# Gelu experts: first-layer weights copied to a fixed place by VectorE, products that give units as rows, a ring of result buffers

### What does this kernel compute?

```
gates = softmax(x_flat @ Wg + bg)
topk_g, topk_i = top_k(gates, 2)
combine = zeros((n, 8)).at[arange(n)[:, None], topk_i].add(topk_g)
h = einsum('nd,edf->enf', x_flat, W1) + b1[:, None, :]
h = gelu(h, approximate=False)
y = einsum('enf,efd->end', h, W2) + b2[:, None, :]
out = einsum('ne,end->nd', combine, y)
```

### What does the change do?

`Places` gets a ring: `results` has 12 buffers for the 23 tiles, and ScalarE waits for the DMA of tile j-12 before it writes the result of tile j (this holds for both mixtures of experts). In `gelu_experts`, VectorE reads the tiles' experts into registers too, and copies the first-layer weights of each tile's expert to one of two fixed places (`weights`). The first layer takes these weights as the stationary operand and lets the turned rows stream by, so that its output has units as rows, in the form that the second layer needs; `turn_hidden` and the copies after it go. TensorE's order becomes: first layer of j+1, rows of j+2, second layer of j.

```diff
@@ -1590,6 +1590,8 @@
 
         class Places:
 
+            RING = 12
+
             def __init__(self, name, there):
                 self.k = {n: sem(f"{name}_{n}") for n in ("chosen", "rank", "slots", "tiles", "places", "staged", "staged2", "targets")}
                 self.there = there
@@ -1609,7 +1611,7 @@
                 self.done, self.expertf = local(name + "_done", [P, SLOTS, E]), local(name + "_expertf", [P, SLOTS])
                 self.expert = local(name + "_expert", [P, SLOTS], U32)
                 self.rows = local(name + "_rows", [P, SLOTS, ROW])
-                self.results = local(name + "_results", [P, SLOTS, D])
+                self.results = local(name + "_results", [P, self.RING, D])
                 self.staged = local(name + "_staged", [P, 2 * TILES, ROW])
                 self.back = self.staged[:].rearrange("p i d -> p (i d)")[:, 0:2 * TILES * D].rearrange("p (i d) -> p i d", d=D)
                 self.targets = local(name + "_targets", [P, SLOTS], U32)
@@ -1627,10 +1629,14 @@
                                      skip_group_check=True)
                 last.then_inc(self.k["rank"], 1)
 
+            def expert_of_tile(self, eng, j):
+
+                return eng.value_load(self.expert[0:1, j:j + 1], min_val=0, max_val=E - 1)
+
             def experts_of_tiles(self, pe):
 
                 pe.wait_ge(self.k["tiles"], 1)
-                return [pe.value_load(self.expert[0:1, j:j + 1], min_val=0, max_val=E - 1) for j in range(SLOTS)]
+                return [self.expert_of_tile(pe, j) for j in range(SLOTS)]
 
             def constants(self, dve):
 
@@ -1709,7 +1715,12 @@
                         pool.wait_ge(self.k["targets"], self.groups.index(j) + 1)
                     pool.wait_ge(copied, j + 1)
                     pool.indirect_dma_start(results_there, bass.IndirectOffsetOnAxis(ap=self.targets[:, j:j + 1], axis=0),
-                                            self.results[:, j], None).then_inc(self.given[j], 16)
+                                            self.results[:, j % self.RING], None).then_inc(self.given[j], 16)
+
+            def result_free(self, eng, j):
+
+                if j >= self.RING:
+                    eng.wait_ge(self.given[j - self.RING], 16)
 
             def all_sent(self, eng):
 
@@ -1744,16 +1755,16 @@
 
         def gelu_experts():
             k = {n: sem("moe_" + n) for n in ("ones", "gx", "gt", "gtc", "bias", "biased", "sum",
-                                              "rows_turned", "rows_copied", "hid", "gelu", "hid_turned", "hid_copied", "y",
+                                              "rows_turned", "rows_copied", "hid", "gelu", "weights", "y",
                                               "y_copied")}
             places = Places("moe_p", rows_there[0])
             choice = Gates("moe_g", moe_g, "moe_g", E, "moe")
             rows, results, back = places.rows, places.results, places.back
             turned = local("moe_turned", [KB, 2, 2, P])
-            hidden = local("moe_hidden", [P, 2, FF])
-            hidden_turned = local("moe_hidden_turned", [P, 2, FC, P])
+            hidden = local("moe_hidden", [P, 2, FC, P])
+            weights = local("moe_weights", [KB, 2, 2, FF])
             RB, TB, YB = 6, 4, 7
-            HALF = FF // 2
+            FH = FC // 2
             with nc.Block() as block:
                 @block.sync
                 def _(sp):
@@ -1776,7 +1787,6 @@
                         last = pe.transpose(PS[0:E, t // 4, (t % 4) * P:(t % 4 + 1) * P], G[:, t, 0:E], ident[:])
                     last.then_inc(k["gt"], 1)
                     of_tile = places.experts_of_tiles(pe)
-                    pe.wait_ge(in_w1, E * 16)
                     pe.wait_ge(in_w2, E * 16)
                     pe.wait_ge(k["gtc"], 2)
                     for i in (10, 15):
@@ -1798,29 +1808,20 @@
                             return
                         pe.wait_ge(k["rows_copied"], j + 1)
                         at_least(pe, k["gelu"], 2 * (j - 1))
-                        for b in range(2):
+                        pe.wait_ge(k["weights"], j + 1)
+                        for f in range(FC):
                             for c in range(2):
-                                last = pe.matmul(PS[:, 2 * (j % 2) + b, 0:HALF], turned[:, j % 2, c, :],
-                                                 W1[:, bass.ds(of_tile[j], 1), c, b * HALF:(b + 1) * HALF],
+                                last = pe.matmul(PS[:, 2 * (j % 2) + f // FH, (f % FH) * P:(f % FH + 1) * P],
+                                                 weights[:, j % 2, c, f * P:(f + 1) * P], turned[:, j % 2, c, :],
                                                  start=(c == 0), stop=(c == 1))
-                            last.then_inc(k["hid"], 1)
-
-                    def turn_hidden(j):
+                            if f % FH == FH - 1:
+                                last.then_inc(k["hid"], 1)
+
+                    def second_layer(j):
                         pe.wait_ge(k["gelu"], 2 * j + 2)
-                        at_least(pe, k["hid_copied"], 2 * j)
-                        for f in range(FC):
-                            last = pe.transpose(PS[:, 5 + f // 3, (f % 3) * P:(f % 3 + 1) * P], hidden[:, j % 2, f * P:(f + 1) * P],
-                                                ident[:])
-                            if f % 3 == 2:
-                                last.then_inc(k["hid_turned"], 1)
-
-                    def second_layer(j):
-                        if j < 0:
-                            return
-                        pe.wait_ge(k["hid_copied"], 2 * j + 2)
                         at_least(pe, k["y_copied"], j)
                         for f in range(FC):
-                            last = pe.matmul(PS[:, YB, 0:D], hidden_turned[:, j % 2, f, :],
+                            last = pe.matmul(PS[:, YB, 0:D], hidden[:, j % 2, f, :],
                                              W2[:, bass.ds(of_tile[j], 1), f, :], start=(f == 0), stop=(f == FC - 1))
                         last.then_inc(k["y"], 1)
 
@@ -1830,9 +1831,7 @@
                     for j in range(SLOTS):
                         first_layer(j + 1)
                         turn_rows(j + 2)
-                        second_layer(j - 1)
-                        turn_hidden(j)
-                    second_layer(SLOTS - 1)
+                        second_layer(j)
                     for t in range(TILES):
                         last = pe.matmul(PS[:, t // 2, (t % 2) * D:(t % 2 + 1) * D], GT[:, t * P:(t + 1) * P], moe_b2[:],
                                          start=True, stop=True)
@@ -1849,17 +1848,19 @@
                     def gelu(j):
                         if j >= SLOTS:
                             return
-                        at_least(act, k["hid_turned"], 2 * (j - 1))
+                        at_least(act, k["y"], j - 1)
                         for b in range(2):
                             act.wait_ge(k["hid"], 2 * j + b + 1)
-                            act.activation(hidden[:, j % 2, b * HALF:(b + 1) * HALF], PS[:, 2 * (j % 2) + b, 0:HALF],
+                            act.activation(hidden[:, j % 2, b * FH:(b + 1) * FH, :],
+                                           PS[:, 2 * (j % 2) + b, 0:FH * P].rearrange("p (f n) -> p f n", f=FH),
                                            ACT.Gelu).then_inc(k["gelu"], 1)
 
                     def result(j):
                         if j < 0:
                             return
                         act.wait_ge(k["y"], j + 1)
-                        act.activation(results[:, j], PS[:, YB, 0:D], ACT.Copy).then_inc(k["y_copied"], 1)
+                        places.result_free(act, j)
+                        act.activation(results[:, j % places.RING], PS[:, YB, 0:D], ACT.Copy).then_inc(k["y_copied"], 1)
 
                     gelu(0)
                     for j in range(SLOTS):
@@ -1885,18 +1886,23 @@
                             dve.tensor_copy(turned[0:KC, j % 2], PS[0:KC, TB, 0:2 * P].rearrange(
                                 "p (c n) -> p c n", c=2)).then_inc(k["rows_copied"], 1)
 
+                    def bring_weights(j):
+                        if j < SLOTS:
+                            at_least(dve, k["hid"], 2 * (j - 1))
+                            dve.tensor_copy(weights[:, j % 2:j % 2 + 1], W1[:, bass.ds(of_tile[j], 1)]).then_inc(k["weights"], 1)
+
+                    of_tile = places.experts_of_tiles(dve)
+                    dve.wait_ge(in_w1, E * 16)
                     dve.wait_ge(k["ones"], 1)
+                    bring_weights(0)
+                    bring_weights(1)
                     rows_copied(0)
                     rows_copied(1)
                     for j in range(SLOTS):
+                        bring_weights(j + 2)
                         rows_copied(j + 2)
                         if j < len(places.groups) - 1:
                             places.take_targets(dve, j)
```

(5 more changed lines are left out.)

### What did one profiled run look like?

One profiled execution on the slowest core, in us unless ns is written; L12 is line 12 of the kernel. 1 busy time (PEld: TensorE's weight loads), 2 busy tenths in 40 slices (PEclk: granted clock), 3 DMA queues, 4 the chain that ended last, 5 costly groups with the idle time before them and its releaser, 6 DMA issues. The chain is left out here.

```text
span 1156.4 us, 25911 instructions
## 1 busy us (share of the span) xinstructions
PE 770.1 (67%) x10871; PEld 564.6 (49%) x10871; DVE 663.2 (57%) x1671; ACT 227.7 (20%) x490; POOL 146.4 (13%) x147
## 2 busy tenths in 40 slices
PE   6885669987998820000001796399995898896994
PEld 6663436766987520000000564178773565543774
DVE  1566786747766469998999535122225466431435
ACT  0224423223443220000000201022220222211220
POOL 1001010132322100000000000511110000050330
PEclk9997886688999965555555656699997879697987
DMA  5004000010000082111110000310002000632112
GB/s 167 3 5 127 0 1 4 4 53 2 4 3 3 29 205 40 45 64 46 46 64 25 2 3 1 103 46 18 18 22 65 1 4 4 145 103 71 39 44 80
DMA packets 36222, 49.31 MB, mean 43 GB/s; under 512 B 8150, under 2 KB 31679, under 8 KB 35626
## 3 DMA queue, kind: packets, MB, share of 16 engines
q1 hardware_dynamic: 27308, 35.61, 11.1%
q0 software_dynamic: 3744, 7.69, 2.0%
q10 hardware_dynamic: 5056, 4.36, 1.2%
HBM read 33.04 MB, written 13.04 MB: 40 GB/s over the span
## 5 line engine op out<-in xcount | busy, mean ns | idle before, releaser
L250 PE MATMUL PS<-mask_block,identb 128*128 128x448 bf16 x418 | 126.2, 449 | 268.2 <-DVEq L1303 220.5
L250 PEld LDWEIGHTS PS<-mask_block,identb 128*128 128x128 bf16 x418 | 48.6, 120 | 322.8 <-issue 296.9
L1803 PE MATMUL PS<-moe_w,moe_turned 97*128 x184 | 63.1, 486 | 0.0
L1823 PE MATMUL PS<-moe_w,moe_hidden_turned 128*128 x276 | 48.8, 327 | 1.9 <-DVE moe_hidden_turned L1898 1.9
L1885 DVE COPY moe_turned<-PS 96x256 f32<-96x256 f32 x23 | 9.7, 420 | 69.2 <-PE PS L1792 69.2
L1898 DVE COPY moe_hidden_turned<-PS 128x384 f32<-128x384 f32 x46 | 23.5, 552 | 45.0 <-PE PS L1812 45.0
L846 POOL TENSOR_TENSOR wr<-wv,minus_half 128x12 f32<-128x12 f32 x16 | 36.3, 2271 | 75.2 <-DVE wv L988 74.6
L1823 PEld LDWEIGHTS PS<-moe_w,moe_hidden_turned 128*128 128x128 f32 x276 | 44.3, 190 | 2.6 <-issue 2.3
L1954 PE MATMUL PS<-XT,w_s_gu 96*128 96x512 f32 x96 | 44.1, 621 | 0.0
L1803 PEld LDWEIGHTS PS<-moe_w,moe_turned 97*128 97x128 f32 x184 | 33.2, 190 | 18.8 <-issue 0.2
L1683 POOL COPY moe_p_staged<-w_lasting 128x16 f32<-128x16 f32 x1 | 0.2, 211 | 310.5 <-POOLq L133 310.5
(11 more groups left out here) (371 smaller groups left out, 1744.8 us busy)
## 6 DMA issues: line engine op xcount, KB each, us to landing
moe_w<-in_moe_w SPq DMA_DIRECT2D x8, 582.0 KB
moe_w<-in_moe_w SPq DMA_DIRECT2D x8, 576.0 KB, 42.5
rows_there<-zero SPq DMA_DIRECT2D x2, 2219.5 KB, 15.2
w_r_gu<-in_r_gu SPq DMA_DIRECT2D x1, 2304.0 KB, 13.2
w_w_qkv<-in_w_qkv SPq DMA_DIRECT2D x1, 1728.0 KB
patches<-in_patches ACTq DMA_DIRECT2D x2, 768.0 KB, 9.9
patches<-in_patches SPq DMA_DIRECT2D x2, 768.0 KB, 13.4
moe_p_rows<-rows_there SPq DMA_DIRECT2D x3, 482.5 KB, 6.8
```

The costliest lines, as they stand in the source:

```text
L250: pe.matmul(PS[:, bank, 0:(H + 2) * GROUP], identb[:], mask_block[:], start=True, stop=True, skip_group_check=True)
L1803: last = pe.matmul(PS[:, 2 * (j % 2) + b, 0:HALF], turned[:, j % 2, c, :], W1[:, bass.ds(of_tile[j], 1), c, b * HALF:(b + 1) * HALF], star ...
L1823: last = pe.matmul(PS[:, YB, 0:D], hidden_turned[:, j % 2, f, :], W2[:, bass.ds(of_tile[j], 1), f, :], start=(f == 0), stop=(f == FC - 1))
```

### How long did it take before?

| | us |
|---|---|
| median of 3 runs (1153.82 to 1181.51) | 1168.81 |
| the profiled execution, its own time | 1158.17 |
| its span in the profile | 1156.4 |
| TensorE busy, of the span | 770.1 (67%) |
| VectorE busy | 663.2 (57%) |
| ScalarE busy | 227.7 (20%) |
| GpSimd busy | 146.4 (13%) |

### What did the forecast say?

TensorE was taken to set the pace in the expert loop: 2.80 + 1.0 + 1.95 = 5.75 us a tile, 0.34 longer, 7 us over some 21 tiles, less about 2 at the end: about 5 more, 1,173 us, range 1,152 to 1,194.

### Faster or slower?

The edit cost 2.3% of the run time.

The changed kernel took 1187.45 us (median of 4 runs, 1182.30 to 1190.83) beside 1163.96 us for the kernel before (median of 4, 1153.82 to 1181.51). The ratio is 1.023, with a 95% interval of 1.013 to 1.033. Run again later, on one chip beside 13 runs of the kernel before, it took 1175.18 us against 1168.81, a ratio of 1.003 (0.999 to 1.008). A ratio with an interval is taken over the fast executions, those within 1.5% of the fastest of their kernel, and is not the quotient of the medians beside it, which for this pair is 1.005. So the changed kernel is slower or level, and how much slower differs from one session to the other. The traces tell which part of that belongs to the change.

The account below looks back on a forecast made before the run.

Parts of the forecast that it names:

- the turning of the hidden units: Expert loop, TensorE: removing this step was to save 0.66 us of the 5.41 us a tile.
- a new wait for the only result bank: Expert loop, before the second layer: TensorE waits 0.49 for the Gelu, 0.33 for the result, 0.20 for signals: 1.0 us a tile.
- So I keep the 2.80: Expert loop: first layer and next rows stay at 2.80 us a tile despite three times the weight loads.
- The second layer was kept at 1.95: Expert loop, TensorE: the second layer takes 1.95 us a tile, as before.
- 7 us more were expected: Expert loop: a tile becomes 5.75 us, 0.34 longer, which over some 21 tiles is 7 us.
- 2 us less were expected: End of the expert loop: the last tiles lose their turning and its copies, about 2 us back.
- If the bank never held TensorE up: Expert loop, alternative case: 0.66 us saved on each tile, time about 1,153 us; no separate chance stated.
- slower by over 2%: Whole kernel: outcome given a chance of 0.10, with about 1,225 us if the clock falls for half the tiles.
- the new waits' letting TensorE's clock fall to half in the loop: Expert loop: clock from 1.00 to 0.50, 4.75 us of products up to twice that, about 1,225 us; chance 0.10.
- VectorE's part: Expert loop: VectorE loses two copies a tile, gains a copy of 1,536 elements a partition, and has room.

### Why was the prediction right, and what it missed?

The prediction named the mechanism: the turning of the hidden units, 0.66 us a tile, would be saved, and a new wait for the only result bank would cost more than that. Both are in the traces, and the sign is right for the stage that the change touches: it became 7.65 us longer, 180.95 to 188.60, where about 5 were expected.

**The main cause.** The second layer of a tile now follows the first layer of the next one. It needs the only result bank back, and ScalarE empties that bank, in order, behind the Gelus of that next tile; the last of these can start only when its first layer ends. So TensorE waits 0.94 us in a tile: the second layer starts at 885.99, and its products would allow 882.15 + 2.90 = 885.05. Per tile, from rows before and after: -0.66 for the turning, +0.94 for the wait, +0.10 for the first layer, +0.10 for the second; together +0.48, which is 5.89 - 5.41. With the copy of the result put ahead of those Gelus, and nothing else changed, a tile fell from 5.89 to 4.85 us, the stage from 188.6 to 166.3, and the kernel took 1148.92 us, a ratio to the kernel before of 0.981 (0.974 to 0.987). With a second bank in place of that, the tile took 4.86 us and the stage 165.4. This, less what the end of the loop gives back, accounts for the stage's 7.65 us; most of the 23.5 us by which the medians of the first session differ lies elsewhere (below).

**Terms that were mis-sized.** The wait was put at 1.0 us a tile, from 0.49 for the Gelu, 0.33 for the copy and an estimated 0.20 for the signals. The rows have 0.39 from the Gelu's start to the copy's (885.03 to 885.42), 0.32 for the copy and 0.25 until the second layer starts.

"So I keep the 2.80" for the first layer and the next rows failed by a little: they take 2.90 (799.61 to 802.51 in the run with the result copied ahead of the Gelus, where nothing waits). The 24 passes of 128 columns take 2.68 us where the 8 of 384 took 2.58, so the three times as many weight loads stay hidden behind the products but for 0.10 us a tile. The second layer was kept at 1.95 and takes 2.05 (885.99 to 888.04) when it starts behind the wait: its first weight load then starts 0.01 us before the first product, where without the wait it starts 0.11 before it and the layer takes 1.95 again. So a tile was put at 5.75 us and is 5.89.

Over the loop two errors partly cancel, and that is luck. TensorE's rows for the first product of the loop, the last first layer and the products behind the last second layer, in the kernel before:

```profile
749.52 5.33 PE L1803 MATMUL PS<-moe_w,moe_turned 97*128 x16
...
863.96 2.75 PE L1803 MATMUL PS<-moe_w,moe_turned 97*128 x8
...
876.20 3.17 PE L1837 MATMUL PS<-w_moe_b,GT 8*128 8x192 f32 x16
```

and in the changed kernel:

```profile
762.66 5.52 PE L1814 MATMUL PS<-moe_turned,moe_weights 97*128 97x128 f32 x48
...
888.04 2.84 PE L1814 MATMUL PS<-moe_turned,moe_weights 97*128 97x128 f32 x24
...
896.85 1.40 PE L1836 MATMUL PS<-w_moe_b,GT 8*128 8x192 f32 x7
```

Up to the last first layer 7 us more were expected, and it is 10.9 more (114.4 before, 125.4 after). For the end of the loop 2 us less were expected, and it is 3.4 less (12.2 before, 8.8 after). If the bank never held TensorE up, the sum had 0.66 us saved on each tile; without the wait it came out as 5.41 - 4.85 = 0.56, and the difference is the first layer's 0.10.

**The forecast time.** 1,173 us stood on a kernel before at 1168.81, and it is 2 us below the median of the repeat on one chip (1175.18, beside 1168.81) and 14 below that of the first session (1187.45, beside 1163.96). That the first session's median lies in the range of 1,152 to 1,194 is luck too: the difference of 23.5 us is nearly five times what was expected, the ratio of 1.023 lies on the side that was given a chance of 0.10 (slower by over 2%, a bound that its interval spans), and the reason given there, a lower clock in the loop, did not occur. The sum had no term for a difference in stages that the change does not touch.

**What of the 23 us does not belong to the change.** The first session gave 1187.45 - 1163.96 = 23.5 us, three times the stage's 7.65. In the traces the rest sits in stages whose code is the same in both kernels, but for the ring in the last experts, whose stage is level (142.8 and 142.7 us). It did not come back: repeated on one chip, the difference of the medians was 6.4 us, and by the stage alone it would be 6.1 (187.1 and 181.0 in the traces). What a stage with the same code does from one execution to the next is seen in the attention of layer 3, between two normalisations (start and end, length, then PE, PEld, DVE, ACT and POOL busy with counts; clock, DMA share, GB/s). The kernel before:

```profile
895.90:996.10 100.20, 88.69 (x1983) 58.53 (x1981) 57.21 (x191) 20.08 (x62) 0.00 (x0) 0.80 0.06 14
```

the changed kernel:

```profile
916.50:1021.60 105.10, 94.86 (x1978) 62.62 (x1977) 57.55 (x192) 20.34 (x62) 0.00 (x0) 0.71 0.05 13
```

the kernel before with the ring of 12 result buffers alone:

```profile
900.38:1006.27 105.89, 94.28 (x1980) 62.10 (x1979) 57.40 (x192) 20.23 (x62) 0.00 (x0) 0.73 0.05 13
```

and the changed kernel with two result banks:

```profile
898.35:992.75 94.40, 81.15 (x1977) 54.52 (x1976) 57.27 (x192) 20.16 (x62) 0.00 (x0) 0.86 0.06 15
```

The same work takes 94.4 us at a mean granted clock of 0.86 and 105.9 at 0.73; VectorE's busy time in it is 57.2 to 57.6 in all four, and TensorE's goes from 81.2 to 94.9. In the other two traces it is 101.4 us at 0.75 (the copy ahead of the Gelus) and 105.1 at 0.71 (the changed kernel again). The long and the short ones are spread over kernels with and without the change.

Ahead of the changed stage they are not. It begins at 709.6 and 714.2 us in the two traces without the copied weights, and at 722.6 to 727.9 in the four with them. Most of that lies in two stages. The attention of layer 1, between two normalisations, takes 97.8 and 99.9 us without, at a mean clock of 0.74 and 0.73, and 101.8 to 108.2 with, at 0.63 to 0.69. The next part (`wide_attention`, from its first gate product to the normalisation behind it) takes 138.9 and 140.3 us without, at 0.95 and 0.94, and 144.8 to 147.2 with, at 0.88 to 0.91. The two stages in the kernel before:

```profile
138.66:236.41 97.75, 83.17 (x1766) 55.18 (x1767) 69.75 (x164) 26.21 (x55) 11.60 (x10) 0.74 0.01 3
246.90:385.80 138.90, 120.96 (x2808) 110.26 (x2807) 84.97 (x177) 49.84 (x77) 41.42 (x20) 0.95 0.03 9
```

and in the changed kernel:

```profile
141.66:243.49 101.83, 88.38 (x1766) 58.90 (x1767) 69.86 (x164) 25.79 (x55) 11.57 (x10) 0.69 0.01 2
253.98:398.77 144.79, 126.87 (x2809) 116.09 (x2808) 84.25 (x178) 49.83 (x77) 41.41 (x20) 0.91 0.03 9
```

Only these six executions were traced, and on one chip the medians less the stage are the same 986 us with and without the change, so this is not shown to be a cost of it; nor is it shown to be chance. Why the first session's executions of the changed kernel were long, all four of which took 1182 us or more, stays open.

**Rivals.** The prediction gave a chance to the new waits' letting TensorE's clock fall to half in the loop. It did not: the clock is 1.00, the 2.4 GHz level, in the stretch with the waits (790 to 820 us) as in that without, and it is so over the whole loop (the same columns):

```profile
762.00:896.00 134.00, 116.35 (x868) 110.94 (x869) 28.32 (x51) 27.56 (x68) 25.90 (x22) 1.00 0.10 31
```

VectorE's part costs nothing on the path: the copy of 1,536 elements a partition takes 0.95 us in the loop (1.76 for a product of two tensors of that size elsewhere in this kernel), and TensorE had no gap left in the runs without the wait for the bank, with these copies in place. The Trainium skill, page "VectorE: DVE Perf Modes", section "Mode 2×_2P — use both read ports for one tensor", says that an fp32 copy within SBUF can go at two elements a cycle where an operation on two tensors can't; the two durations agree with that. VectorE's reading of the tiles' experts into registers ahead of the loop does not delay it: from the start of the stage to the first product of the loop it is 40.1 us, and 39.9 before. The ring of result buffers, put alone into the kernel before, left the tile at 5.41 us and the kernel at a ratio of 0.990 (0.980 to 1.000).

### What carries over to other kernels?

When a step is taken out of a software pipeline, its neighbours move closer together, and a buffer that was free long before its use may now be emptied just behind work that depends on the newest step: follow each engine's program order for every buffer that has only one copy. Here the change was worth 0.56 us a tile (0.66 for the removed step, less 0.10 for the shorter passes), the new wait took 1.04 with what it adds to the second layer (5.89 - 4.85), and swapping two calls in ScalarE's loop gave that back. And before a difference of one or two per cent is explained, cut the span at places that both kernels share: if most of it lies where the code is the same, repeat the pair before giving it a cause.

### What did the runs show of the hardware that was not expected?

- Weight loads for fp32 products nearly keep up with passes of only 128 columns: at a granted clock of 1.00, 24 loads and 24 passes take 2.68 us, 112 ns a pair, where 8 passes of 384 columns take 2.58.
- Waits of 0.94 us in every 5.89 us, all through the loop (762 to 896 us), left TensorE's granted clock at 1.00.
- The same attention code took from 94.4 to 105.9 us in executions of different kernels, with a mean granted clock between 0.86 and 0.71, a mix of the two levels; 13 executions of the kernel before, on one chip, spread from 1162.03 to 1178.66 us.
